# Splitting VectorE's slot-table preparation over the joints of three dense graph layers

### What does this kernel compute?

```python
src = concat([edge_index[0], loop]); dst = concat([edge_index[1], loop])
norm = rsqrt(deg)[src] * rsqrt(deg)[dst]
def conv(h, W, b): return segment_sum((h @ W)[src] * norm[:, None], dst) + b
h = relu(conv(x, W0, b0)); h = relu(conv(h, W1, b1)); h = relu(conv(h, W2, b2))
x = layernorm(x + log_softmax(h))
# second: weights (w - min)/(max - min), four relations, two layers:
# segment_sum over edges of w * (h[src] @ W[type]), plus h @ root + bias
```

### What does the change do?

In layer 0's last block VectorE now takes its first six largest values, waits for the last window to be built, and runs the first half of prepare_parts (place_in_parts) ahead of scale_block of the last block. In layer 1 the largest value of a chunk is taken once per loop round (largest_in_turn, chunks 0 to 4), chunk 5 beside the last blocks, and chunk 6 after the last; keep_ranks of the last part goes behind the last scale_block. In layer 2 the three over16 steps are put between table chunks 2 and 3, and 3 and 4; the value steps of place_edges go ahead of its wait for over_summed, and TensorE's matmul for it comes after the first 7 tiles of block 0 instead of after 28.

```diff
--- before.py
+++ after.py
@@ -1421,6 +1421,12 @@
                     then(v.tensor_reduce(hmax[:, c:c + 1], hT[:, c * CN:(c + 1) * CN], AX.X, ALU.max,
                                          apply_absolute_value=True))
 
+            def largest_in_turn(c):
+
+                v.wait_ge(block_next, c * 2 + BLOCKS)
+                v.tensor_reduce(hmax[:, bass.ds(c - 1, 1)], hT[:, bass.ds((c - 1) * CN, CN)], AX.X, ALU.max,
+                                apply_absolute_value=True)
+
             def normalise_weights():
 
                 then(v.tensor_tensor(span[:, 0:1], ext_all[:, 0:1], ext_all[:, 1:2], ALU.add))
@@ -1461,16 +1467,21 @@
                     build_beside(BLOCKS // 2 - 1, 0, layer)
                 scale_block(BLOCKS - 2, 0, layer)
                 if layer > 0:
+                    if layer == 1:
+                        largest_of([CHUNKS - 2], layer + 1)
                     build_beside(BLOCKS // 2 - 1, 1, layer)
+                if layer == 0:
+                    largest_of(range(CHUNKS - 1), layer + 1)
+
+                    v.wait_ge(window_built, BLOCKS * BW + 2 * QW)
+                    place_in_parts()
+                scale_block(BLOCKS - 1, 1, layer)
                 if layer == 1:
                     keep_ranks(Step(0, PARTS - 1))
                 if layer < GCN_LAYERS - 1:
-                    largest_of(range(CHUNKS - 1), layer + 1)
-                scale_block(BLOCKS - 1, 1, layer)
-                if layer < GCN_LAYERS - 1:
                     largest_of([CHUNKS - 1], layer + 1)
 
-            def prepare_parts():
+            def place_in_parts():
 
                 normalise_weights()
                 slot_i, late = slot_f.bitcast(I32), slice(LATE * PT, TILES)
@@ -1494,6 +1505,11 @@
 
                 then(v.scalar_tensor_tensor(temp[:, late], dst_f[:, late], float(EARLY * CN), temp[:, late],
                                             op0=ALU.is_lt, op1=ALU.add))
+
+            def prepare_parts():
+
+                slot_i = slot_f.bitcast(I32)
+                temp = in_kept(TILES * (VALS // 2 + 1) + TILES // 2, TILES)
                 then(v.scalar_tensor_tensor(grp16, temp, float(NONE + 1), slot_f, op0=ALU.mult, op1=ALU.add))
                 then(v.tensor_scalar(slot_i, rel_i[:, :], 2, 2 * P - 1, ALU.logical_shift_right, ALU.bitwise_and))
                 then(v.tensor_copy(vals[:, :, 3], slot_i))
@@ -1543,13 +1559,24 @@
                     v.tensor_reduce(of_part(at, rank16), ranks[:, 0:left, :].rearrange("p g k -> p k g"), AX.X, ALU.add)\
                      .then_inc(rank_kept, 1)
 
+            def find_over(c):
+
+                if c == 2:
+                    then(v.tensor_scalar(over16, rank16, float(CAP), None, ALU.is_gt))
+                    then(v.scalar_tensor_tensor(over16, rank16, 0.0, over16, op0=ALU.is_equal, op1=ALU.add))
+                if c == 3:
+                    then(v.scalar_tensor_tensor(over16, grp16, float(NONE), over16, op0=ALU.is_lt, op1=ALU.mult))
+
             def place_edges():
 
                 other, other_i, slot_i = off_f, off_f.bitcast(I32), slot_f.bitcast(I32)
-                then(v.tensor_scalar(over16, rank16, float(CAP), None, ALU.is_gt))
-                then(v.scalar_tensor_tensor(over16, rank16, 0.0, over16, op0=ALU.is_equal, op1=ALU.add))
-                then(v.scalar_tensor_tensor(over16, grp16, float(NONE), over16, op0=ALU.is_lt, op1=ALU.mult))
                 v.tensor_tensor_scan(over_so_far, mask16, over16, 0.0, ALU.mult, ALU.add).then_inc(over_ready, 1)
+                for which, (op, by) in enumerate(((ALU.bitwise_and, R * P - 1), (ALU.logical_shift_right, 9))):
+                    value = vals[:, :, 3 + which]
+                    then(v.tensor_scalar(other_i, rel_i[:, :], by, None, op))
+                    then(v.tensor_tensor(other, other_i, value, ALU.subtract))
+                    then(v.tensor_tensor(other, other, over16, ALU.mult))
+                    then(v.tensor_tensor(value, value, other, ALU.add))
                 v.wait_ge(over_summed, 1)
                 then(v.tensor_tensor(slot_f.rearrange("p (n k) -> p n k", k=PT),
                                      over_so_far.rearrange("p (n k) -> p n k", k=PT),
@@ -1561,13 +1588,6 @@
                 then(v.tensor_scalar(other, slot_f, float(ST * P), None, ALU.is_le))
                 then(v.tensor_reduce(placed, other, AX.X, ALU.add))
                 v.sem_inc(placed_ready, 1)
-
-                for which, (op, by) in enumerate(((ALU.bitwise_and, R * P - 1), (ALU.logical_shift_right, 9))):
-                    value = vals[:, :, 3 + which]
-                    then(v.tensor_scalar(other_i, rel_i[:, :], by, None, op))
-                    then(v.tensor_tensor(other, other_i, value, ALU.subtract))
-                    then(v.tensor_tensor(other, other, over16, ALU.mult))
-                    then(v.tensor_tensor(value, value, other, ALU.add))
                 then(v.tensor_scalar(slot_f, slot_f, -1.0, None, ALU.add))
                 then(v.tensor_copy(other_i, slot_f))
                 then(v.tensor_scalar(slot_i, other_i, P - 1, None, ALU.bitwise_and))
@@ -1639,6 +1659,8 @@
                         tiles = slice(c * CT, (c + 1) * CT)
                         v.scalar_tensor_tensor(g16[:, 1, tiles, :], table_bank(c), scale, g16[:, 0, tiles, :],
                                                op0=ALU.mult, op1=ALU.subtract).then_inc(low_ready, 1)
+                        if layer == 2:
+                            find_over(c)
                     if layer == 0:
                         build_hots(0)
                         build_hots(1)
@@ -1659,6 +1681,8 @@
                         with v.Fori(1, BLOCKS // 2 - 1) as c:
                             for s in range(2):
                                 build_and_scale(c, s, layer)
+                            if layer == 1:
+                                largest_in_turn(c)
                     last_blocks(layer)
                 finish_slots(Step(0, PARTS - 1))
                 v.wait_ge(block_scaled, BLOCKS * GCN_LAYERS + 2)
@@ -2120,7 +2144,7 @@
                             mm.then_inc(piece_used if k < PIECES - 1 else block_summed, 1)
                         if h in BESIDE_TILES[0:len(steps_of)]:
                             (rank_in_part if layer == 1 else sum_slots)(steps_of[BESIDE_TILES.index(h)])
-                    if first and s == 0 and k == PIECES // 2:
+                    if first and s == 0 and k == 0:
                         pe.wait_ge(over_ready, 1)
                         pe.matmul(pb[:, 0, 0:PARTS], before16[:, :],
                                   over_so_far.rearrange("p (n k) -> p n k", k=PT)[:, :, PT - 1],
```

### What does the profiler show before the change?

One profiled execution on the slowest core, in us unless ns is written; L12 is line 12 of the kernel. 1 busy time (PEld: TensorE's weight loads), 2 busy tenths in 40 slices (PEclk: granted clock), 3 DMA queues, 4 the chain that ended last, 5 costly groups with the idle time before them and its releaser, 6 DMA issues.

```text
span 2312.2 us, 87464 instructions
## 1 busy us (share of the span) xinstructions
PE 2053.0 (89%) x32260; PEld 1500.0 (65%) x32260; DVE 1936.8 (84%) x5691; ACT 1087.3 (47%) x2584; POOL 602.5 (26%) x629
## 2 busy tenths in 40 slices
PE   7589999999799997698988589999998889999994
PEld 6446666666444445354545238999997369999983
DVE  7699999996889996787877858999997279999986
ACT  0167777774000001000001557777775557777765
POOL 1101111110000000000000215666663046666660
PEclk9769999999899998799999699999999999999996
DMA  3024443336788884577771353334342523333332
GB/s 103 23 98 196 195 182 169 159 170 262 271 285 281 279 280 144 164 249 236 245 250 45 109 181 94 98 99 105 99 103 75 215 81 97 105 100 99 103 94 61
DMA packets 120384, 358.57 MB, mean 155 GB/s; under 512 B 44306, under 2 KB 52220, under 8 KB 118492
## 3 DMA queue, kind: packets, MB, share of 16 engines
q1 hardware_dynamic: 93340, 319.81, 40.8%
q0 software_dynamic: 17008, 35.29, 6.4%
q10 hardware_dynamic: 9936, 2.13, 0.5%
HBM read 247.47 MB, written 109.70 MB: 154 GB/s over the span
## 4 chain that ended last, share of the span: by engine, by line
PE 58%; DVE 26%; issue 11%; DVEq 2%; ACT 2%; POOL 0%; ACTq 0%; DMA 0%; POOLq 0%
PE pa L2115 12%; PE pc L1893 11%; PE pa L1878 10%; DVE kept L1444 9%; PE pb L1905 5%; PE pb L1912 4%; PE pw L1878 3%; PE pw L1983 2%; PE pb L1983 2%; DVE kept L1439 2%; PE pa L2055 2%; PE pw L2101 2%; DVE kept L1530 1%; DVE kept L1519 1%; DVE kept L1539 1%
## 5 line engine op out<-in xcount | busy, mean ns | idle before, releaser
L730 POOL DMA_INDIRECT kept<-rel_table,kept x512 | 502.8, 982 | 462.4 <-DMA kept<-rec_dram 309.0
L2115 PE MATMUL pa<-big,g 128*128 128x448 f16 x2744 | 548.1, 357 | 4.8 <-issue 4.8
L2115 PEld LDWEIGHTS pa<-big,g 128*128 128x128 f16 x2744 | 264.9, 99 | 239.7 <-issue 16.5
L801 ACT ACTIVATE pa<-pa,kept 128x128 f32<-128x128 f32 x1024 | 278.7, 349 | 243.9 <-PE pa L1878 242.2
L1444 DVE TENSOR_SCALAR kept<-iota,kept 128x196 f16<-128x196 f16 x1568 | 317.3, 272 | 0.0
L2055 PE MATMUL pa<-big,g 128*128 128x448 f16 x1372 | 316.1, 353 | 0.8 <-POOL big L753 0.8
L1893 PE MATMUL pc<-dis,hT 128*128 128x224 f16 x2560 | 268.7, 260 | 1.5 <-issue 1.5
L1243 DVE TENSOR_SCALAR dis<-iota,kept 128x224 f16<-128x224 f16 x1280 | 266.4, 290 | 0.0
L1893 PEld LDWEIGHTS pc<-dis,hT 128*128 128x128 f16 x2560 | 235.9, 98 | 15.4 <-issue 1.9
L801 ACT ACTIVATE big<-pw 128x784 f32 (+2 forms) x245 | 190.6, 778 | 84.1 <-PE pw L2072 40.1
L1250 DVE TENSOR_TENSOR hT<-pa,hT 128x512 f16<-128x512 f32 x256 | 174.6, 682 | 61.7 <-ACT hT L801 60.3
(11 more groups left out here) (313 smaller groups left out, 2965.5 us busy)
## 6 DMA issues: line engine op xcount, KB each, us to landing
big<-a_dram SPq DMA_DIRECT2D x196, 784.0 KB, 4.2
a_dram<-big SPq DMA_DIRECT2D x14, 5488.0 KB, 15.2
big<-list_dram SPq DMA_DIRECT2D x128, 320.0 KB
rel_table<-big SPq DMA_DIRECT2D x98, 256.0 KB, 2.0
kept<-rel_table,kept POOLq DMA_INDIRECT x512
kept<-rec_dram SPq DMA_DIRECT2D x128, 30.0 KB
out<-big SPq DMA_DIRECT2D x6, 448.0 KB
rec_dram<-kept ACTq DMA_DIRECT2D x64, 30.0 KB, 2.8
```

Of the source, the lines that this page charges most:

```text
L730: pool.indirect_dma_start(out=part_rows[:, at.q * OT + t, :], out_offset=None, in_=rel_tables[d], in_offset=bass.IndirectOffsetOnAxis(ap=r ...
L801: return act.activation(out_, in_, func, **kw)
L2115: mm = pe.matmul(pa[:, s, 0:GB], g16[:, half, h, :], a_blocks[:, s, h, :], start=(h == 0 and half == 0), stop=(h == NODE_TILES - 1 and hal ...
```

### What were the times without the change?

| what | before |
|---|---|
| median time | 2314.41 us |
| profiled execution: time, span | 2313.91 us, 2312.2 us |
| TensorE busy (matmul) | 2053.0 us, 89% |
| VectorE busy | 1936.8 us, 84% |
| ScalarE, GpSimd busy | 1087.3 us, 602.5 us |
| DMA | 155 GB/s over the span |
| chain that ended last | TensorE 58%, VectorE 26%, issue 11% |
| layer 1, table chunks done to first scale_block | 588.43 to 619.13 us |
| of it L1426 to L1495 | 588.43 to 600.75 us |
| layer 1's loop, a rank step's 20 matmuls | 3.97 us |
| layer 2, over16 steps L1549 to L1551 | 909.40 to 911.90 us |
| layer 2, value steps L1567 to L1570, twice | 929.27 to 941.14 us |
| one reduction of 128x896 (L1421) | 1.09 us |

### Did it help?

Run time went down by 0.72%.

The kernel takes 2296.97 us (median of four runs, 2293.87 to 2298.46) against 2313.24 us before, measured beside it; the ratio is 0.9928, with a 95% interval of 0.9911 to 0.9945. That is 16.3 us faster. The forecast was 26 us faster, 2288 us, and the range ended at 2296 us.

What follows compares the result with a forecast made beforehand. The prediction took the kernel to be held where TensorE stands still for VectorE, at three joints of the dense layers. Its terms, -12.5 + 0.3 - 8.3 + 6.4 - 11.0 - 1.0 = -26.1 us, gave 2288 us, range 2282 to 2296 us.

Steps and rivals of the forecast that it cites:

- Opening of layer 1: Start of layer 1: half the table preparation fits a VectorE wait; minus 10.0 us waiting, minus 2.5 us slow clock, plus 0.3 us.
- Joint between layers 1 and 2: Between layers 1 and 2: with one reduction left after the last block, TensorE's 8.40 us wait goes, minus 8.3 us.
- Opening of layer 2: Start of layer 2: mask and value steps fill VectorE waits; minus 11 us of TensorE waiting, about 1 us less slow clock.
- Layer 1's loop: Loop of layer 1, bound by VectorE: six reductions of 1.1 us each cost almost their whole length, plus 6.4 us.
- the way to the slower side: Layer 1's loop: six longer waits each lower TensorE's clock, some 6 us each, 36 us; about 2324 us; slower: chance 0.02.
- That all of the gain would reach the end: Whole kernel: nothing beside these stages would end later than they do, so all of the 26.1 us reaches the end.

### Why the prediction had the direction right and the size wrong

The kernel became 16.3 us faster, 2313.24 to 2296.97 us, because VectorE's table preparation left the path on which TensorE stood still for it. With the preparation moved at the openings of layers 1 and 2, and the six reductions left in a row at the joint of these layers, the kernel took 2290.05 us, 24 us under the kernel before. The other half of the change, the reductions spread over layer 1's loop, made the kernel slower: with it alone the kernel took 2319.86 us, a ratio of 1.0019 (1.0009 to 1.0029) to the kernel before. The forecast was 2288 us, in a range to 2296 us, and it missed the time by 9 us. One term, the cost of the reductions in the loop, was too low by 8.8 us; what the other steps missed (-1.0, -0.7, +1.1 and, behind them, +2.4 us) nearly cancels.

**Opening of layer 1: right.** The forecast was that half of the preparation, 12.3 us, fits into VectorE's 12.30 us wait in layer 0's last block, and that 10.0 us of TensorE's wait and 2.5 us of slow clock go. VectorE's last preparing step ended as the block's sum came; TensorE's wait fell from 10.62 to 0.60 us and the 20 matmuls behind it from 6.72 to 3.97 us. TensorE is 13.2 us earlier two blocks on, where 12.2 was forecast (0.4 us of it TensorE had already when the layer's blocks began, 588.21 against 588.61 us).

**Joint between layers 1 and 2: right.** Forecast minus 8.3 us, measured minus 9.0 us: the 8.40 us wait for the reductions is gone.

**Opening of layer 2: the wait right, the clock not.** Forecast minus 11 us of waiting and 1 us of clock. TensorE's wait fell from 17.09 to 6.18 us, minus 10.9 us. The clock gave nothing: the 16 matmuls that took 4.75 us behind the wait of 17 us take 4.92 us behind the one of 6 us. That is one trace each: with GpSimd's multiply cut to 8 columns the same 16 took 3.44 us behind a wait of 6.20 us. What a wait of this length costs in clock is not fixed by its length.

**Layer 1's loop: this step failed.** It said that each of the six reductions, put into a loop in which VectorE has 0.19 us of slack in a block, costs its own length, 6.4 us in all. The loop grew by 15.2 us. The reasoning on the slack was right: with each reduction put behind the first compare and scan of its block instead of in front of them, the loop grew by 5.4 us and the kernel took 2287.76 us. The prediction's sum put two costs of the place at nothing:

- *The scan was pushed into GpSimd's multiply.* VectorE's scan of 520 columns took 1.24 us as long as it began ahead of GpSimd's multiply of hT. A reduction of 1.08 us ahead of it makes it begin 0.34 us into that multiply (712.15 against 711.81 us), and it ends 1.1 us after the multiply's end: 2.05 us. So TensorE, whose small rank matmul needs the scan, waits 2.46 us in place of 0.65, 1.81 us more and not 1.1. With GpSimd's multiply cut to 8 columns all 64 scans took 1.24 us again and the waits 1.65 us. The reduction itself, run across GpSimd's multiply, stays at 1.06 us. The Trainium skill, in SBUF — State Buffer, section Who interferes with whom, states the rule: a VectorE instruction with two SBUF inputs contends with a GpSimd instruction that reads SBUF; one with a single SBUF input, outside the two-port modes, does not contend. The Trainium skill, on the same page, section Summary: rules for kernel authors, adds that the second one to issue is blocked until the first finishes. The trace agrees on who is held up: the scan of two SBUF inputs took 0.81 us more, the reduction of one input nothing. Counted from the scan's recorded start, a wait to the multiply's recorded end would be 0.95 us.
- *The clock fell behind some of the longer waits.* Behind three of the six waits of 2.46 us the 20 matmuls took 5.65 us instead of 3.97. The views of stretches of the kernel after show the granted clock behind two of them, the one that ended at 714.26 us, where it fell, and the one that ended at 757.52 us, where it did not; the columns after the stretch are its length, the busy times of TensorE, its weight loads, VectorE, ScalarE and GpSimd, then the clock and the DMA engines:

```profile
714.40:716.40 2.00, 2.00 (x10) 0.97 (x9) 1.74 (x6) 0.00 (x0) 0.00 (x0) 0.76 0.00 0
716.40:718.40 2.00, 2.00 (x7) 0.76 (x5) 1.97 (x3) 0.00 (x0) 0.00 (x0) 0.50 0.99 295
718.40:720.40 2.00, 2.00 (x11) 1.01 (x10) 1.75 (x6) 0.00 (x0) 0.00 (x0) 0.89 0.26 107
...
757.50:759.50 2.00, 1.98 (x12) 1.07 (x13) 1.74 (x5) 0.00 (x0) 0.00 (x0) 1.00 0.00 0
759.50:761.50 2.00, 2.00 (x13) 1.03 (x12) 1.97 (x4) 0.00 (x0) 0.00 (x0) 1.00 0.92 254
```

A clock of 0.50 is the lower level, 1.2 GHz. At the waits of 1.65 us (GpSimd's multiply cut short) and of 0.78 us (reductions behind the scan) it fell none of six times. The length of the wait alone does not decide it: layer 2 of the kernel after has 12 waits of 2.28 to 2.75 us, and the 20 matmuls behind ten of them ran at full pace, 3.94 or 3.95 us. The prediction named a falling clock in the loop as the way to the slower side, but gave it no place in its sum; it was real, but at 1.7 us a time in three of six cases, where that way needed 6 us in all six.

The sum by rows: a pair of the loop's blocks takes 40.11 us before (744.04 to 784.15 us) and, with one reduction in it, 41.76 us after without a clock drop (672.50 to 714.26) and 43.26 us with one (714.26 to 757.52). Six times 1.65 and three times 1.5 is 14.4 us of the 15.2 us. (Both are a little under the 1.81 us of waiting and the 1.7 us of slow matmuls, since TensorE makes up some of each in the rest of the pair.)

**That all of the gain would reach the end: nearly.** Of the 17.9 us gained at layer 2's opening 15.5 reached the end of the profiled execution. 1.5 us of the rest went in layer 2's last block, where 20 matmuls took 5.08 us instead of 3.94 behind the last of the waits that both kernels have there (2.28 and 2.27 us), and the 13 slot matmuls just ahead of them took 1.09 us instead of 0.67. Row of the kernel after:

```profile
1221.73 5.08 PE L2139 MATMUL pa<-big,g 128*128 128x448 f16 x20
```

Of the four kernels of the experiments one (GpSimd's multiply cut to 8 columns, 5.15 us) has a slow stretch at this wait and three have none. Whether such drops make up part of the spread of 4.6 us between runs of one kernel is not shown: each kernel has one trace.

### What carries over to other kernels?

Work costs nothing where it is moved into a wait that is as long as it, and its full price in a loop whose engine has no wait; here the same reductions were worth 9 us at the joint and cost 15 us in the loop. When an instruction is put in front of others on VectorE, look at what GpSimd does in the next two microseconds: the price is not only the instruction's length, but also where it pushes the one behind it: behind the scan in place of ahead of it, the same six reductions made the kernel 9 us faster (2287.76 in place of 2296.97 us). And where waits of an engine get longer than those it had, count the clock with them, in the sum and not only in the range.

### What did the runs show that had not been expected?

- A VectorE scan of 1.24 us that begins within GpSimd's multiply of 1.29 us takes 2.05 us; a reduction of a float32 array beside the same multiply takes 1.06 us, and an addition with one operand in PSUM 0.67 us, as always. The stretch shows as a longer duration of the instruction, not as idle time, so no view of waits names GpSimd.
- Waits of the same 2.46 us, at the same place of the loop, lowered TensorE's clock in three of six cases in one kernel and four of six in another. In layer 2, waits as long (2.27 to 2.76 us) lowered it once in 12 times in the kernel before and twice in the one after. What decides stays open; that none of the waits of 1.65 us did so is six cases of one profiled execution.
